# A decoder layer with routed experts: the first rotation on VectorE, and the batch ends on ScalarE

**Trace summary.** The page is one execution under the profiler, slowest core; times in us unless marked ns, Lnnn a source line. Parts: engine busy times, 40 slices in busy tenths (PEclk is TensorE's granted clock), DMA queues, the critical chain, the costliest instruction groups (busy, mean ns, idle before and its releaser), DMA issues. The chain is left out here.

```text
span 1797.2 us, 42452 instructions
## 1 busy us (share of the span) xinstructions
PE 1569.9 (87%) x12826; PEld 1399.1 (78%) x12826; DVE 1376.0 (77%) x3230; ACT 952.9 (53%) x2610; POOL 1162.8 (65%) x1595
## 2 busy tenths in 40 slices
PE   5999999999999999999999998553569989999950
PEld 4888988998998998988898897443458888778850
DVE  4678888888888888888888887467857777777845
ACT  2556667666666666666766766200334334434417
POOL 4577677677777767767767764200088888888743
PEclk9899999999999999999999999866779999999985
DMA  5433333343343443433433431100045545444438
GB/s 182 135 95 117 116 119 114 118 115 113 114 126 109 118 123 104 126 115 108 124 113 114 120 110 53 35 23 0 4 163 123 135 115 144 116 132 122 112 58 340
DMA packets 152995, 203.23 MB, mean 113 GB/s; under 512 B 27937, under 2 KB 130209, under 8 KB 147185
## 3 DMA queue, kind: packets, MB, share of 16 engines
q1 hardware_dynamic: 136880, 176.88, 31.4%
q0 software_dynamic: 14336, 17.35, 5.7%
q10 hardware_dynamic: 1728, 8.39, 1.1%
HBM read 134.28 MB, written 68.26 MB: 113 GB/s over the span
## 5 line engine op out<-in xcount | busy, mean ns | idle before, releaser
L942 ACT ACTIVATE probs_a<-bank,nmax 128x128 f32<-128x128 f32 x1024 | 298.1, 398 | 16.0 <-DVE nmax L1172 14.7
L1931 PE MATMUL cbank<-xeT,w 128*128 128x512 f32 x768 | 197.9, 416 | 28.6 <-ACT h_full L1996 25.6
L1996 ACT ACTIVATE h_full<-cbank,b 128x512 f32<-128x512 f32 x128 | 88.3, 690 | 243.8 <-PE cbank L1931 186.2
L1931 PEld LDWEIGHTS cbank<-xeT,w 128*128 128x128 f32 x768 | 151.0, 200 | 70.2 <-ACT h_full L1996 31.7
L1172 DVE TENSOR_REDUCE nmax<-bank 128x4 f32<-128x512 f32 x256 | 174.9, 683 | 34.4 <-PE bank L631 34.3
L1948 PE MATMUL cbank<-w,h 128*128 128x256 f32 x1536 | 184.3, 280 | 0.6 <-DVE h L2048 0.6
L1948 PEld LDWEIGHTS cbank<-w,h 128*128 128x128 f32 x1536 | 181.1, 188 | 1.7 <-DVE h L2048 1.0
L646 PE MATMUL bank<-ident,probs_a 128*128 128x128 f32 x1024 | 156.4, 275 | 0.8 <-ACT probs_T L952 0.7
L631 PE MATMUL bank<-kstack,qstack 128*128 128x256 f32 x512 | 151.8, 378 | 0.0
L646 PEld LDWEIGHTS bank<-ident,probs_a 128*128 128x128 f32 x1024 | 120.5, 141 | 19.6 <-ACT probs_a L942 7.9
L1883 POOL DMA_INDIRECT x_rows<-y,scatter_rows x64 | 106.6, 1665 | 24.8 <-issue 16.7
(11 more groups left out here) (259 smaller groups left out, 4522.3 us busy)
## 6 DMA issues: line engine op xcount, KB each, us to landing
qk_halves<-qkT SPq DMA_DIRECT2D x64, 512.0 KB, 2.6
w_raw<-in_w SPq DMA_DIRECT2D x32, 1024.0 KB, 4.8
qstack<-qk_halves SPq DMA_DIRECT2D x192, 128.0 KB, 2.9
kstack<-qk_halves SPq DMA_DIRECT2D x384, 64.0 KB, 2.9
normed_rows<-row SPq DMA_DIRECT2D x64, 136.0 KB, 1.8
xT_raw<-in_xT SPq DMA_DIRECT2D x64, 128.0 KB, 2.4
xb<-in_x SPq DMA_DIRECT2D x32, 256.0 KB, 2.7
cT_raw<-in_cT SPq DMA_DIRECT2D x32, 256.0 KB, 3.0
```

The costliest lines, as they stand in the source:

```text
L942: last = act.activation(probs_a[:, t, h], bank[t % 2][:, h * T:(h + 1) * T], ACT.Exp, bias=nmax[:, UNITS * j + t, h:h + 1])
L1931: last = pe.matmul(bank[m % 2][:], w1[:, k, a, c, m * P:(m + 1) * P], xeT[:, b, c, :], start=(s == 0 and c == 0), stop=(s == 2 and c == DC ...
L1996: act.activation(h_full[:, m % 2], bank[m % 2][:], ACT.Gelu, bias=b1[:, k, m:m + 1]).then_inc(gelu_ready, 1)
```

**Old kernel.**

| | before |
|---|---|
| time, median of 3 runs | 1795.59 us (1790.83 to 1804.35) |
| profiled execution | 1798.95 us, its span 1797.2 us |
| PE busy | 1569.9 us (87%) |
| VectorE (DVE) busy | 1376.0 us (77%) |
| ScalarE (ACT) busy | 952.9 us (53%) |
| GpSimd (POOL) busy | 1162.8 us (65%) |
| PE busy, 100 to 1100 us | 992.7 us |
| PE busy, 0 to 31 us | 10.7 us |
| mean granted TensorE clock | 0.942 |

**Computes.**

```python
def rope(x):
    ...
    x1 = x[..., 0::2]
    x2 = x[..., 1::2]
    return jnp.concatenate([x1 * cos - x2 * sin, x1 * sin + x2 * cos], axis=-1)
q = rope(heads(x @ W_q.T + b_q))
k = rope(heads(x @ W_k.T + b_k))
...
logits = xn @ router_weight.T + router_bias
probs = jax.nn.softmax(logits, axis=-1)
_, idx = jax.lax.top_k(logits.T, top_k)
xe = xn[idx]
h = jnp.einsum('ecd,efd->ecf', xe, fc1_weight) + fc1_bias[:, None, :]
h = jax.nn.gelu(h, approximate=False)
y = jnp.einsum('ecf,edf->ecd', h, fc2_weight) + fc2_bias[:, None, :]
gates = jnp.take_along_axis(probs.T, idx, axis=1)
...
output = jnp.where(assigned, output / jnp.where(assigned, gate_sums, 1.0), output)
```

**Patch.** In the first pair (`g == 0`) the rotation is done by VectorE right after it has added the bias; GpSimd leaves it out. TensorE's first wait asks for the first split weight (wqk) alone, and the second (wv) is waited for ahead of the first product that reads it. In the choice of tokens, the product that gives the ranks is made in eight pieces, each transposed as soon as it is there. The eight comparisons that fill `ended` go from VectorE to ScalarE as signs, and the batch number is got from the sum of signs by a scale and an offset. ScalarE also converts the high digit, and VectorE copies the batches out after the first quarter of the digits.

```diff
@@ -327,6 +327,9 @@
             for i in range(LAST_FULL + 1, LAST_PASS + 1):
                 body(i)
 
+        def by_dve(g):
+            return isinstance(g, int) and g == 0
+
         def unit(i, s):
 
             pair, s = (i, s) if 0 <= s < G * UNITS else (i + 1, s - G * UNITS) if s >= 0 else (i - 1, s + G * UNITS)
@@ -452,7 +455,7 @@
                 pool.tensor_tensor(cT[:, 1], cT_raw[:], cT[:, 0].bitcast(F32), ALU.subtract).then_inc(cT_ready, 1)
 
             def rope_products_of(g, j):
-                if not exists(g):
+                if not exists(g) or by_dve(g):
                     return
                 n = G * g + j
                 v = qkb[:, j].rearrange("p (h two k) -> p h two k", two=2, k=HD // 2)
@@ -562,7 +565,7 @@
 
         @block.tensor
         def _(pe):
-            pe.wait_ge(w_ready, FIRST_PARTS)
+            pe.wait_ge(w_ready, 1)
             pe.wait_ge(consts, N_FIXED)
 
             def split_product(out, stationary, moving, chunks):
@@ -590,6 +593,8 @@
                 if not exists(g):
                     return
                 tok = slice(j * T, (j + 1) * T)
+                if isinstance(g, int) and g == 0 and j == 0:
+                    pe.wait_ge(w_ready, FIRST_PARTS)
                 if j == 0:
                     need(pe, qkb_ready, G * (g + 1))
                 else:
@@ -1147,6 +1152,21 @@
                 need(dve, qk_done, n + 1)
                 dve.tensor_tensor(qkb[:, j], bank[5][:], bqkv[:, 0:2 * D], ALU.add).then_inc(qkb_ready, 1)
 
+            def first_rope(g, j):
+                if not by_dve(g):
+                    return
+                n = G * g + j
+                both = [P, 2 * H, 2, HD // 2]
+                v = qkb[:, j].rearrange("p (h two k) -> p h two k", two=2, k=HD // 2)
+                r = roped[:, j].rearrange("p (h two k) -> p h two k", two=2, k=HD // 2)
+                need(dve, rope_ready, n)
+                need(dve, qkb_ready, n + 1)
+                dve.tensor_tensor(by_cos[:], v, rope_cos[:].unsqueeze(2).to_broadcast(both), ALU.mult).then_inc(rope_products, 1)
+                dve.tensor_tensor(by_sin[:], v, rope_sin[:].unsqueeze(2).to_broadcast(both), ALU.mult).then_inc(rope_products, 1)
+                need(dve, rope_products, 2 * n + 2)
+                dve.tensor_tensor(r[:, :, 0], by_cos[:, :, 0], by_sin[:, :, 1], ALU.subtract)
+                dve.tensor_tensor(r[:, :, 1], by_sin[:, :, 0], by_cos[:, :, 1], ALU.add).then_inc(rope_ready, 1)
+
             def v_out(g, j):
                 if not exists(g):
                     return
@@ -1347,6 +1367,7 @@
                         qkT_low(i + 1, 0)
                     if s == 4:
                         qk_out(i + 1, 1)
+                        first_rope(i + 1, 1)
                         mixedT_low(i - 2, 0)
                     if s == 6:
                         qkT_low(i + 1, 1)
@@ -1386,6 +1407,7 @@
                             norm2(i - 2, j)
                         values_out(i - 1, 0, 0)
                         qk_out(i + 2, 0)
+                        first_rope(i + 2, 0)
                         for j in range(G):
                             rms_norm(i - 2, j)
                     if isinstance(i, int) and i == 0:
...
...
@@ -1566,9 +1594,9 @@
             pe.wait_ge(counted, COUNTS + 2)
             pe.matmul(total[:, 0:1], earlier_chunk[:], count[:, 0:1], start=True, stop=True).then_inc(totalled, 1)
 
-            pe.wait_ge(placed, 1)
             last = None
             for k in range(KB):
+                pe.wait_ge(placed, k + 1)
                 last = pe.transpose(placeT[:, k], same[:, k * P:(k + 1) * P], ident[:])
             last.then_inc(transposed, 1)
 
@@ -1679,25 +1707,22 @@
             dve.tensor_copy(before[:, 1:2], total[:, 0:1]).then_inc(step, 1)
             dve.wait_ge(step, s + 6)
 
-            dve.tensor_tensor_scan(place[:], ones[:], hits[:], before[:, 1:2], ALU.mult, ALU.add).then_inc(step, 1)
-            dve.wait_ge(step, s + 7)
-            dve.tensor_tensor(same[:], place[:], hits[:], ALU.mult).then_inc(placed, 1)
+            dve.tensor_tensor_scan(place[:], ones[:], hits[:], before[:, 1:2], ALU.mult, ALU.add).then_inc(counted_ends, 1)
+            dve.wait_ge(counted_ends, 1)
             for k in range(KB):
-                dve.tensor_scalar(ended[:, k], slot_no[:], place[:, (k + 1) * P - 1:(k + 1) * P], None, ALU.is_ge).then_inc(ended_ready, 1)
+                dve.tensor_tensor(same[:, k * P:(k + 1) * P], place[:, k * P:(k + 1) * P], hits[:, k * P:(k + 1) * P], ALU.mult).then_inc(placed, 1)
             dve.wait_ge(transposed, 1)
             for k in range(KB):
                 last = dve.tensor_scalar(slot[:, :, k, :], placeT[:, k].rearrange("p (e c) -> p c e", e=E), -1.0, None, ALU.add)
             last.then_inc(step, 1)
+            dve.wait_ge(step, s + 7)
+            flat = slot[:].rearrange("p c k e -> p (c k e)")
+            dve.tensor_scalar(digit_hi[:], flat, SLOT_LO.bit_length() - 1, None, ALU.arith_shift_right).then_inc(digits_split, 1)
+            dve.tensor_scalar(digit_lo[:], flat, SLOT_LO - 1, None, ALU.bitwise_and).then_inc(step, 1)
             dve.wait_ge(step, s + 8)
-            flat = slot[:].rearrange("p c k e -> p (c k e)")
-            dve.wait_ge(batches_done, 1)
-            dve.tensor_copy(batches[:], table3[0:E, :]).then_inc(batches_ready, 1)
-            dve.tensor_scalar(digit_hi[:], flat, SLOT_LO.bit_length() - 1, None, ALU.arith_shift_right).then_inc(step, 1)
-            dve.tensor_scalar(digit_lo[:], flat, SLOT_LO - 1, None, ALU.bitwise_and).then_inc(step, 1)
-            dve.wait_ge(step, s + 10)
-            dve.tensor_copy(slot_hi[:], digit_hi[:]).then_inc(step, 1)
             dve.tensor_copy(slot_lo[:], digit_lo[:]).then_inc(step, 1)
-            dve.wait_ge(step, s + 12)
+            dve.wait_ge(step, s + 9)
+            dve.wait_ge(hi_cast, 1)
 
             def digits(quarter):
 
@@ -1714,16 +1739,19 @@
                 last.then_inc(lo_ready, 1)
             for quarter in range(QUARTERS):
                 digits(quarter)
+                if quarter == 0:
+                    dve.wait_ge(batches_done, 1)
+                    dve.tensor_scalar(batches[:], table3[0:E, :], 0.5, float(B // 2), ALU.mult, ALU.add).then_inc(batches_ready, 1)
 
             dve.scalar_tensor_tensor(gated[:].rearrange("p b e -> p (b e)"), slot[:].rearrange("p c k e -> p (c k e)"), 0.0,
                                      probs[:].rearrange("p b e -> p (b e)"), ALU.is_ge, ALU.mult).then_inc(step, 1)
+            dve.wait_ge(step, s + 10)
+            dve.tensor_reduce(out=gate_sum[:], in_=gated[:], axis=AX_X, op=ALU.add).then_inc(step, 1)
+            dve.wait_ge(step, s + 11)
+            dve.tensor_scalar(empty[:], gate_sum[:], 0.0, None, ALU.is_le).then_inc(step, 1)
+            dve.wait_ge(step, s + 12)
+            dve.tensor_tensor(gate_sum[:], gate_sum[:], empty[:], ALU.add).then_inc(step, 1)
             dve.wait_ge(step, s + 13)
-            dve.tensor_reduce(out=gate_sum[:], in_=gated[:], axis=AX_X, op=ALU.add).then_inc(step, 1)
-            dve.wait_ge(step, s + 14)
-            dve.tensor_scalar(empty[:], gate_sum[:], 0.0, None, ALU.is_le).then_inc(step, 1)
-            dve.wait_ge(step, s + 15)
-            dve.tensor_tensor(gate_sum[:], gate_sum[:], empty[:], ALU.add).then_inc(step, 1)
-            dve.wait_ge(step, s + 16)
             dve.reciprocal(gate_scale[:], gate_sum[:]).then_inc(scale_ready, 1)
             dve.wait_ge(table_done, 1)
             dve.tensor_tensor(own_ids[:].rearrange("p q l e -> p (q l e)"), table[0:SLOT_HI * QUAD, :], own_expert[:].rearrange("p q l e -> p (q l e)"),
@@ -1734,7 +1762,7 @@
             dve.wait_ge(batches_stored, 32)
             dve.wait_ge(slots_loaded, 16)
             dve.tensor_tensor(slot_rows[:], slot_rows[:], slot_batches[:], ALU.add).then_inc(step, 1)
-            dve.wait_ge(step, s + 17)
+            dve.wait_ge(step, s + 14)
 
         @block.scalar
         def _(act):
@@ -1742,8 +1770,18 @@
             act.activation(same_expert_bf[:], same_expert[:], ACT.Copy).then_inc(expert_bf_ready, 1)
             act.wait_ge(ordered_ready, 1)
             act.activation(lower[:].unsqueeze(2), ordered[:].bitcast(U16).rearrange("p (n two) -> p n two", two=2)[:, :, 0:1], ACT.Copy).then_inc(lower_ready, 1)
+            act.activation(sign_pad[:], same_expert[0:1, 0:1], ACT.Sign)
             act.activation(expert_of[:], same_expert[:].rearrange("p (e c) -> p e c", e=E)[:, :, 0], ACT.Copy).then_inc(expert_of_ready, 1)
             act.wait_ge(loaded, 16 * len(consts))
+            act.wait_ge(counted_ends, 1)
+            act.activation(ends[:].unsqueeze(2), place[:].rearrange("p (k n) -> p k n", k=KB)[:, :, P - 1:P], ACT.Copy, bias=0.5, scale=-1.0).then_inc(ends_ready, 1)
+            act.wait_ge(ends_ready, 1)
+            for k in range(KB // 2):
```

(11 more changed lines are left out.)

**After the run.** Change in run time: -0.41%.

The changed kernel takes 1786.21 us (median of 19 runs, 1776.8 to 1797.63) against 1793.29 us for the kernel before (median of 19 runs, 1782.42 to 1804.35). The ratio is 0.9959 with a 95% interval of 0.9942 to 0.9977, so it is faster by 7.4 us, with an interval of 4.1 to 10.4 us. (The ratio is taken over all runs; the two medians lie 7.1 us apart.) The profiled execution has a span of 1783.5 us against 1797.2 before.

A forecast was written before the change was run, and what follows sets the result against it. Serial chains bound the start and, on VectorE, the choice of tokens; PE is 99% busy in the loop. Savings of 3.4 and 3.4 us, 6.8 of 1795.6, gave 1789 us, range 1782 to 1796.

The forecast's parts named there:

- its two terms: Start of the kernel, 3.4 us saved before the first scores; choice of tokens, 3.4 us saved on VectorE; together 6.8 us.
- The first product's wait: Kernel start: TensorE's first product need not wait for wv, as wqk is ready at 8.36 against 10.07 us; saves 1.7 us.
- The rotation: Kernel start, first block: moved from GpSimd (13.80 to 17.90 us) to VectorE it takes 2.4 us, which saves 1.7 us.
- the allowance for waits: First rotation on VectorE: unsized waits, included in 2.4 us with two passes at 0.69 us and two at 0.4.
- The first scores: End of the start: they wait for the first block's stacks and come 3.4 us earlier; nothing later absorbs the shift.
- The choice of tokens: VectorE is the path there: it loses 5.4 us of work and waits, gains some back, leaving 3.4 us saved.
- the pieces' extra cost: Choice of tokens: eight products instead of one add an estimated 0.4 us on VectorE.
- the wait for the last transposes and the lost overlap: Choice of tokens: 0.9 us added for the last piece's transposition, formerly hidden by the comparisons, and lost overlap of passes.
- the moved batch copy: Choice of tokens: the batch copy, now between digit quarters, adds 0.7 us back.
- The rival: Token choice and start: slow last quarter, conversion delayed 4 to 5 us, hidden start gain: about 1797 us; no separate chance.
- The term for everything unedited: Rest of the kernel: no gain or loss counted outside the start and the choice of tokens.

**Why the prediction was right.**

The forecast was 1789 us, a gain of 6.8 us from 1795.6; measured were 1786.2 us against 1793.3, a gain of 7.4 us by the ratio (4.1 to 10.4). That the two agree within 0.6 us is closer than the times can show. What bears the forecast out are its two terms, read in the traces.

**The main cause.** Two serial stretches, in which the other engines wait for one chain of short instructions, became shorter: the start by about 4 us and the choice of tokens by 3.4. The long loop of the first stage did not use up the gain of the start. From the fifth to the sixty-first normalisation of heads (each ends the attention of one block of 128 tokens) all eight profiled kernels, the two and six with a part of the change, took 957.2 to 958.0 us. Between the start and the loop lies the filling of the pipeline, and there a single profile does not show the gain: at the fifth normalisation of heads the four kernels with both edits of the start (the narrower first wait and the rotation on VectorE) were 2.6 to 6.7 us ahead of the kernel before, on average 4.3, as the granted clock in the fill varied from 0.86 to 0.96. With the start's edits alone the kernel took 0.996 of the time before (0.9936 to 0.9983), which is 7.2 us less (3.1 to 11.5), and with those of the choice of tokens alone 0.9969 (0.9945 to 0.9993), 5.6 us less (1.3 to 9.9). Both are faster and both intervals hold what the traces show, but they are too wide to measure it; the two figures add up to more than the 7.4 us of the whole change.

**The first product's wait, forecast at 1.7 us.** With the wait alone changed, product and rotation began 1.65 us earlier and the first scores 1.82 us. Right.

**The rotation, forecast at 2.4 us on VectorE, a gain of 1.7.** It took 2.12 us after the bias, a gain of 1.98. The two sums took 0.42 us each, and in both pairs the second instruction started before the first had ended (12.18, then 12.79, with 0.69 us each), so the allowance for waits was too large by 0.3 us. GpSimd had taken 1.26 us for the same product of 512 numbers per partition that takes VectorE 0.69. The Trainium skill, GPSIMD Engine Reference, section 3.1, measures a ratio of 1.96 for an addition of two tensors of 2048 numbers; this trace agrees in kind, with 1.26 to 0.69 us, a ratio of 1.8, for a product of 512.

**The first scores, forecast 3.4 us earlier.** They were 4.10 us earlier. Of this 3.62 us lie before the stacks' transfers (the split of the first queries and keys ends at 16.80 us, before at 20.42), and 0.48 us in the transfers, 9.07 us against 9.55. The latter is luck and not of the change: the same stretch took 9.04 us in the kernel with only the token edits, and 9.47 us in the one that differs from the changed kernel by the comparisons put back on VectorE.

**The choice of tokens, forecast at 3.4 us.** It gained 3.42 us. To the first digits it gained 3.91 us, and the batch copy takes 0.6 us back after the first quarter. The 3.91 us can be followed from kernel to kernel. With the eight comparisons made as signs by ScalarE, but the ranks still made in one product, VectorE took up the transposed ranks 1.02 us earlier (5.67 us after the start of the running sum, against 6.69). Making the ranks in eight pieces gave another 0.94 us (4.73). From there to the first digits it became 1.95 us shorter (3.77 against 5.72), in all four kernels with the late batch copy and the conversion on ScalarE: 1.37 us as the wait for the batch sums and the batch copy left this stretch, and 0.58 us as ScalarE converts the high digit. So no single edit is the main part. Putting the comparisons back on VectorE in the changed kernel lost 2.43 us and making the ranks in one product lost 0.94, but these two losses do not add up to shares: with the comparisons back on VectorE, the pieces have no wait left to save and cost 0.48 us, so that comparisons and pieces together are worth 1.96 us. In the forecast's items, the pieces' extra cost was 0.48 us where 0.4 had been set, the wait for the last transposes and the lost overlap 1.04 where 0.9 had been set, and the moved batch copy 0.6 where 0.7 had been set. The Trainium skill, VectorE: DVE Perf Modes, in its section on the fixed extra latency per instruction, advises tiles of at least 512 elements, since each small tile pays the latency anew. The trace shows that price, 1.71 us for eight pieces of 128 against 1.23 for one product, but it decides the other way here, as the pieces let TensorE's 1.97 us of transposes run beside the products.

**The rival.** It was that TensorE's last 64 products for the token lists would fall on the slow side of their alternation (5.39 instead of 3.77 us), that ScalarE's signs would delay the conversion of the high digit, and that the gain of the start would be hidden behind the stack transfers. None of it came: the last quarter took 3.78 us (3.77 before), ScalarE had been idle for 1.92 us when the high digit was ready, and the first scores moved by all that the chain in front of the transfers had gained. ScalarE's other four signs ended at 1251.10 us, 0.1 us before the first digits were ready for it, so there was little to spare.

**What the sum left out.** The term for everything unedited was zero, which the times of 19 runs each allow. It does not hold for a pair of profiles: theirs differ by 13.7 us.

**What to carry to other kernels.**

In a stretch where engines take turns, price the chain instruction by instruction: moving one link to the faster engine, or letting the next link start on a piece, gave here what the rows said, within half a microsecond. In such a chain, cut an operation in pieces when the wait that it saves on the next engine (1.42 us) is more than the pieces' own extra time (0.48 us), and when no other work covers that wait: behind the comparisons on VectorE the pieces would have cost 0.48 us and saved nothing. Do not take what is lost by undoing one edit for that edit's share of the gain. Do not read a 0.4% change from the spans of two profiles: read the edited stretches, and compare the unedited ones to see what the clock did.

**What the runs showed of the hardware.**

The threshold search is the same code in all eight kernels, and took from 61.00 to 71.46 us. VectorE's busy time in it is the same to 0.03 us (48.45 to 48.48); PE's is not. Here, in columns (start and end, length, busy time of PE, PEld, DVE, ACT and POOL, granted clock, DMA share, GB/s), is the window of the search of the kernel before:

```profile
1170.17:1241.63 71.46, 36.90 (x392) 33.06 (x392) 48.46 (x183) 1.49 (x3) 0.00 (x0) 0.67 0.02 6
```

and that of the kernel with the start's edits alone:

```profile
1164.56:1225.56 61.00, 27.30 (x392) 24.20 (x392) 48.45 (x184) 1.48 (x3) 0.00 (x0) 0.92 0.02 7
```

PE's timeline in one of the search's rounds, of the kernel before:

```profile
1182.62 2.74 PE L1546 MATMUL total<-over,same_expert_bf 128*128 128x128 bf16 x24 [1.84 <-DVE over L1625]
```

and of the kernel with the start's edits alone:

```profile
1182.49 1.51 PE L1568 MATMUL total<-over,same_expert_bf 128*128 128x128 bf16 x24 [1.84 <-DVE over L1647]
```

PE is idle for the same 1.84 us before the round, and then works at one of its two levels, 1.2 or 2.4 GHz, so that the 24 products take 2.74 or 1.51 us. A level may last over successive rounds: the next round of each kernel took 2.74 and 1.51 us again. A round is 1.2 us longer at the low level, and the length of the search goes with the number of its 16 rounds that are low: 2 in the shortest (61.00 us), 7 in the changed kernel (66.84), 9 with one product (69.40), 11 in the kernel before (71.46). The first round and the ninth are low in all eight profiles (2.4 to 2.7 us). In front of the first PE is idle for 10.7 to 10.9 us. Between the eighth and the ninth it has only eight products, which take 0.62 us in all eight; in the kernel with the start's edits alone, 1.85 us of idle time stand in front of them and 1.48 us behind. What differs is how soon the clock comes back: the second round is already fast in the shortest search, and only the seventh in the kernel before. So the eight profiles lie up to 10.5 us apart in the search, which is more than either edit's gain. What picks the moment was not tried; it differs between executions whose code up to there is the same.

In the fill, PE's timeline of the kernel with the start's edits alone, after an idle time of 2.12 us:

```profile
74.72 0.92 PE L620 MATMUL bank<-ident,roped 128*128 128x128 f32 x4 [2.12 <-POOL roped L478]
75.44 1.06 PE L651 MATMUL bank<-ident,probs_a 128*128 128x128 f32 x4
```

and of the changed kernel, after one of 1.77 us:

```profile
74.58 0.63 PE L620 MATMUL bank<-ident,roped 128*128 128x128 f32 x4 [1.77 <-POOL roped L478]
75.05 0.60 PE L651 MATMUL bank<-ident,probs_a 128*128 128x128 f32 x4
```

The one fell to the low level and the other stayed at the high one. The length of the wait alone does not say when the fall comes: in the kernel before, after 2.31 us of idle time, the same transposes of queries and keys still took 0.63 us, and the four of probabilities behind them 0.77. Whether the 0.35 us between the first two decided it was not tested. The Trainium skill, TensorE: Matmul & The Clock Gate, in its section on oscillation, describes a kernel in which PE falls back to the low clock at its waits for transfers; here the trace shows such a fall after a wait for GpSimd's rotation, with the same four transposes of probabilities at 1.06 instead of 0.60 us.
